# Windowed attention with a mixture of experts: the transposed scores as row-tiled products in bursts of four banks, without stacked copies

## The chip, the cores and the metric

One Trainium2 chip, 8 cores. Each core runs the same program on its own sequence of 1024 tokens by 256 features (the input is 8 x 1024 x 256). The metric is the device time of the slowest core, in microseconds (us).

## The reference

`x = x + attn(layernorm(x))`, then `x = x + ffn(layernorm(x))`, in fp32.

The attention is three levels of windowed self-attention, each with its own weights, 8 heads of 32 features, and windows of 128, 256 and 512 tokens that overlap by 64:

```
for level in range(3):
    stride = chunk - 64
    outs = [mha(cur[:, i:i + chunk], *params[level]) for i in range(0, L, stride)]
    cur = concatenate(outs, axis=1)[:, :L]; chunk *= 2
```

`mha` is q, k, v projections with bias, softmax of `q k^T / sqrt(32)`, the product with v, and an output projection. The feed-forward part is one shared and eight routed experts of hidden size 128; the router takes the best two of eight by sqrt(softplus(logit)).

## The kernel before, in words

Only tokens that reach the output are computed. That leaves 7 windows of 128 tokens (level 0), 4 of 256 (level 1) and 2 of 512 (level 2). A *unit* is as many windows as fill 512 columns, so each level has two units (level 0: 4 and 3 windows; level 1: 2 and 2; level 2: 1 and 1), and every unit has four *steps* (window, tile of 128 keys), but the second unit of level 0, which has three. Heads go in two groups of four (`hg`).

For each unit `attention_plan` (line 136) emits operations, in an order that every engine walks for its own part:

- `K`, `Q` (line 1034): a projection of four heads for all tokens of the unit, six matmuls in fp32r (high and low parts; `three_pass`, line 1004). ScalarE stores the high part in `pack` (line 699), VectorE the low part (line 806). Head g of the group lies in partitions 32g to 32g+31.
- `V` (line 1042): two tiles of values, 12 matmuls; ScalarE copies (line 704).
- `S` (line 1052): scores of the high parts of one head, with a contraction of 32 rows, one bank each. VectorE takes the row maxima (line 814) into `mx`.
- `MT` (line 1064): one transpose of all maxima of the unit; VectorE writes the negated rows in a high and a low part to `nm` (lines 821, 824), and the SP queue copies them (line 552) below the stacked operands.
- The stacked copies (lines 539 to 546): when the last `Q` of a unit is split, the SP queue issues 12 DMAs that copy `pack` to `stacked`, so that for each head K_hi, K_hi, K_lo lie in rows 0 to 95 of one operand and Q_hi, Q_lo, Q_hi in the other. Rows 96 and 97 are ones and the two parts of the negated maximum. GpSimd writes the ones (line 620). The next unit's `K` waits until these copies are done (line 695), and a unit's first scores wait for the copies and the rows (lines 1075, 1076).
- `ST` (line 1069): transposed scores of one step, one bank at a time, with a contraction of 98 rows: one matmul per head. Two banks (`st0`, `st1b`) alternate: matmul k waits for the exp of k-2 (line 1079). ScalarE takes the exp of a bank, 512 columns, to `probs` (line 718). A step is 1 such item in level 0, 2 in level 1, 4 in level 2.
- `PS`, `PV` (line 1086): the sums of probabilities and the products with v, four heads in four groups of 32 array columns, eight matmuls each (fp32 in two parts).
- `INV`, `NORM` (lines 826, 844): VectorE inverts the sums and normalises; GpSimd makes the low part of the next level's input (line 640).
- Fills: `PT`, `PB`, `PC`, `PR` (line 1121) prepare the folded weights and biases of levels 1 and 2 (in the trace: bias products line 1140, weight products line 1146), and the experts' operations lie beside the last unit's steps, at places that `place_tasks` picks.

`spaced` (line 87) spreads the next unit's `K`, `Q`, `V`, `S` over the present unit's items by prices, between positions in `SLOT`. Eight PSUM banks: `o` and `sum`, two for `ST`, and four (`a0`, `a1`, `f0`, `f1`) for the rest: attention operations rotate over all four until the first output projection (`OP`), fills over `f0`, `f1`, and over four when the first `OP`s are done (lines 334 to 349).

Of the kernel before, what the change touches and what calls it, by code (L numbers as in the profile page):

```python
# [40 lines left out]
class Level:  # L41


    def __init__(self, width, out_len):
        self.width = width
        self.stride = width - OVERLAP
        self.windows = -(-out_len // width)
        self.out_len = out_len
        self.tokens = (self.windows - 1) * self.stride + width
        self.ktiles = width // P  # L50
        self.heads_per_item = BANK // width
        self.items = 4 // self.heads_per_item
        self.per_unit = BANK // width
        self.units = [list(range(u, min(u + self.per_unit, self.windows)))
                      for u in range(0, self.windows, self.per_unit)]
# [19 lines left out]


# [10 lines left out]
def spaced(chunks, side, start, end):  # L87

    end = min(end, len(chunks))
    price = [PRICE.get(op[0], 0.5) for op in side]  # L90
    total, out, done, spent = sum(price), [], 0, 0.0
    for c, some in enumerate(chunks):
        out.append(list(some))
        room = total if c >= end - 1 else max(0, c - start + 1) * total / max(1, end - start)
        while done < len(side) and spent + price[done] / 2 <= room:
            out[-1].append(side[done])
            spent += price[done]
            done += 1
    return out


def ahead(levels, l, u):

    lev = levels[l]
    tiles = len(lev.steps(u))
    values = [("V", l, u, v) for v in range(0, tiles, 2)]
    out = [(kind, l, u, hg) for hg in range(2) for kind in "KQ"]
    if u:

        out, values = out + values, []  # L110
    for hg in range(2):
        chunks = -(-lev.unit_cols(u) // P // lev.heads_per_item)
        scores = [("S", l, u, hg, c, g) for c in range(chunks) for g in range(4)]
        half = len(scores) // 2
        out += scores[:half] + values[hg:hg + 1] + scores[half:]
    return out + [("MT", l, u)]


def weighted_sums(levels, l, u):

    lev, out, owed = levels[l], [], []
    for hg in range(2):
        steps = lev.steps(u)
        for j in range(len(steps)):
            items = [("ST", l, u, hg, j, i) for i in range(lev.items)]
            half = (len(items) + 1) // 2
            cut = 2 if len(owed) == 4 else 1
            for k, it in enumerate(items):
                out.append((owed[:cut] if k == half else []) + [it])
            out[-1] += owed[cut:] if len(items) > half else owed  # L130
            owed = [("PS", l, u, hg, j), ("PV", l, u, hg, j)]
        owed = [owed[0], ("INV", l, u, hg), owed[1], ("NORM", l, u, hg)]
    return out, owed


def attention_plan(levels, out_tiles):

    units = [(l, u) for l in range(len(levels)) for u in range(2)]
    prep = {l: [("PT", l), ("PB", l)] + [("PC", l, m, c) for m in range(2) for c in range(2)] for l in (1, 2)}
    fill = lambda ops: [("FILL", op) for op in ops]  # L140

    def preparing(kinds):
        level2 = {"PT": prep[2][:1], "PB": prep[2][1:2], "PC": prep[2][2:]}
        return [op for kind in kinds for op in level2.get(kind, [(kind,)])]

    plan = [("T1", 0), ("T1", 1)]
    first = ahead(levels, *units[0])
    one, two, done, past = START
    plan += first[:one] + fill(prep[1][:2]) + first[one:two] + fill(prep[1][2:done]) + first[two:]
    second = ahead(levels, *units[1])  # L150
    plan += second[:4] + fill(prep[1][done:past]) + second[4:6] + fill(prep[1][past:])
    for k, (l, u) in enumerate(units):
        chunks, owed = weighted_sums(levels, l, u)
        n = len(chunks)
        if k + 1 < len(units):
            side = second[6:] if k == 0 else ahead(levels, *units[k + 1])
            start, end, maxima = SLOT[k]
            parts = spaced(chunks, side[:-1], start, end)
            parts[min(maxima, n - 1)].append(side[-1])
            if k in LATER:  # L160
                kinds, start, end = LATER[k]
                extra = fill(preparing(kinds))
                parts = [a + b[len(c):] for a, b, c in zip(parts, spaced(chunks, extra, start, end), chunks)]
            for part in parts:
                plan += part
            plan += owed + fill(preparing(TRAIL.get(k, ())))
        else:
            for c, part in enumerate(chunks):
                plan += part
                if c == FIRST_OUT:  # L170
                    plan += [("OP", t) for t in range(0, out_tiles // 2, 2)]
                if c >= FIRST_OUT:
                    plan.append(("HOOK", 1.0))
            plan += owed + [("HOOK", None)]
            plan += [("OP", t) for t in range(out_tiles // 2, out_tiles, 2)]
            plan.append(("HOOK", None))
    return plan
# [4 lines left out]
SLOT = {0: (1, 6, 7), 1: (1, 7, 7), 2: (1, 15, 15), 3: (0, 14, 15), 4: (3, 30, 30)}  # L182
LATER = {2: (("PR", "PW1", "PWO", "PX"), 8, 13)}

TRAIL = {0: ("PC",), 1: ("PT", "PB")}


START = 14, -1, 4, 5

PRICE = dict(K=1.20, Q=1.20, V=2.20, S=0.90, MT=0.5, PC=1.0)  # L190


FIRST_OUT, EARLY_END, COVER_END = 4, ("W2", 0, 0, 0), ("W2", 0, 1, 1)
# [42 lines left out]
def place_tasks(tasks, hooks):  # L236
# [10 lines left out]
    for room in hooks:  # L247
        new = {}
        for i, (v, _) in best.items():
            for j in range(i, min(i + 6, len(tasks)) + 1):  # L250
# [31 lines left out]
def block_kernel(nc, x, winT, wout0, wout1, woutT, bins, bouts, wrT, ebias,  # L282
# [28 lines left out]
    a_items = [op for op in attn if op[0] in ("T1", "K", "Q", "V", "S", "MT", "OP")]  # L311
    a_no = numbered(a_items)
    a_act_no = numbered([op for op in a_items if op[0] == "V"])
    a_dve_no = numbered([op for op in a_items if op[0] != "V"])
# [4 lines left out]
    mt_no = numbered([op for op in attn if op[0] == "MT"])  # L319
    unit_no = {(l, u): l * 2 + u for l in range(NL) for u in range(2)}  # L320
# [13 lines left out]
    own, shared = {False: (0, 1), True: (2, 3)}, {False: (0, 1, 2, 3), True: (2, 3)}  # L334
    bank_no, last_in, latest, turn = {}, {}, {}, {False: 0, True: 0}
    for is_fill, op in steps:
        if op == ("OP", 0):
            shared = own
        key = op[:3] if op[0] == "W2" else op
        if (key in f_no or key in a_no) and key not in bank_no:  # L340
            ring = shared[is_fill]
            bank_no[key] = ring[turn[is_fill] % len(ring)]
            turn[is_fill] += 1
# [913 lines left out]
```

## Time and profile before

| | |
|---|---|
| three runs of the kernel, slowest core | 373.53, 374.52, 374.8 us; median 374.52 |
| profiled execution: span of its slowest core (7) | 372.3 us |
| spans of the eight cores | 365.1 to 372.3 us |
| mean granted TensorE clock, core 7 | 0.876 |
| busy: TensorE matmul, weight load | 326.9 us (88%), 214.3 us (58%) |
| busy: VectorE, ScalarE, GpSimd | 202.8 (54%), 126.9 (34%), 55.6 us (15%) |
| DMA: bytes, of these the stacked copies | 28.28 MB; 72 DMAs of 256 KB |

The profile is of one execution; of its own time the page gives the span, from the first to the last instruction of the slowest core, which is 2.2 us under the median of the runs. PE is TensorE, PEld its weight loads, DVE VectorE, ACT ScalarE, POOL GpSimd, SPq the queue of SyncE that issues DMAs. Matmuls overlap in the pipeline, so the distance from start to start tells more than a matmul's own duration. The granted clock is told as a share: 1.0 is 2.4 GHz, 0.5 is 1.2 GHz.

### The profile page before, as it was taken

What the parts mean: (1) busy time and instruction counts of PE and PEld (TensorE: products, weight loads), DVE (VectorE), ACT (ScalarE), POOL (GpSimd) and SP (SyncE); (2) the same over time, 40 slices, a digit from 0 to 9 for tenths busy, and PEclk for the clock granted to TensorE, in tenths of its full rate; (3) what the DMA queues carried; (4) which work ended last, traced back from release to release, by engine and by line L of the source; (5) the groups of instructions that cost most, each with busy time, mean ns of one, the idle gap of its engine ahead of it and who ended that gap; (6) DMA issues with size and microseconds to landing.
All of it is one profiled execution on the core that took longest, in us unless ns stands there. A gap on an engine that the chain in (4) does not pass through costs nothing.

```text
span 372.3 us, 5402 instructions; the slowest of 8 cores (365.1 to 372.3 us)
## 1 busy us (share of the span) xinstructions
PE 326.9 (88%) x2018; PEld 214.3 (58%) x2018; DVE 202.8 (54%) x447; ACT 126.9 (34%) x234; POOL 55.6 (15%) x65
## 2 busy tenths in 40 slices
PE   7298889999889979199796999989989999999896
PEld 2188567667688633165444643325256487878685
DVE  3954135528632297147953349763563648938270
ACT  1230142133104451043132554444646505424150
POOL 4800000110000010100101000931320142030300
PEclk9768786599857996589786999999969999999999
DMA  6709869003970693509600294000000000000000
GB/s 168 255 0 208 180 139 202 7 0 84 209 174 6 142 197 85 164 0 205 136 2 4 41 213 87 2 4 0 2 1 2 0 3 29 0 31 0 29 1 28
DMA packets 16268, 28.28 MB, mean 76 GB/s; under 512 B 3005, under 2 KB 10867, under 8 KB 16243
## 3 DMA queue, kind: packets, MB, share of 16 engines
q1 hardware_dynamic: 16243, 27.94, 33.6%
q8 instruction: 16, 0.26, 0.3%
q14 instruction: 9, 0.07, 0.1%
HBM read 7.78 MB, written 1.05 MB: 24 GB/s over the span
## 4 chain that ended last, share of the span: by engine, by line
PE 61%; DVE 15%; issue 12%; DMA 3%; POOL 3%; SPq 3%; ACT 2%; POOLq 0%; DVEq 0%; ACTq 0%
PE f L1009 9%; PE a L1009 9%; PE sum L1105 8%; PE o L1105 6%; PE st L1082 5%; DVE mx L814 5%; PE st1b L1082 5%; PE a L1060 3%; PE f L1146 3%; SPq L545 3%; PE f L1060 3%; DMA stacked<-pack 2%; PE a L1210 2%; DVE probs L783 2%; POOL cw L663 2%
## 5 line engine op out<-in xcount | busy, mean ns | idle before, releaser
L718 ACT ACTIVATE probs<-st 128x512 f32<-128x512 f32 (+2 forms) x55 | 32.2, 585 | 69.2 <-PE st L1082 69.0
L814 DVE TENSOR_REDUCE mx<-f 128x1 f32<-128x512 f32 (+3 forms) x58 | 37.0, 673 | 17.2 <-PE f L1060 12.7
L640 POOL TENSOR_TENSOR xt_lo<-o_n,xt_hi 128x512 fp32r<-128x512 f32 (+2 forms) x12 | 14.1, 1178 | 212.7 <-DVE xt_hi L851 212.7
L718 ACT ACTIVATE probs<-st1b 128x512 f32<-128x512 f32 (+2 forms) x55 | 32.1, 583 | 32.5 <-PE st1b L1082 32.5
L1082 PE MATMUL st<-stacked 98*128 98x256 f32 (+2 forms) x92 | 30.9, 406 | 13.3 <-issue 12.4
L814 DVE TENSOR_REDUCE mx<-a 128x1 f32<-128x512 f32 (+3 forms) x54 | 34.9, 673 | 13.7 <-PE a L1060 11.3
L1082 PEld LDWEIGHTS st<-stacked 98*128 98x128 f32 x92 | 17.0, 216 | 35.9 <-issue 19.6
L1105 PE MATMUL sum<-probs,ones 128*32 128x512 f32 (+4 forms) x368 | 36.2, 471 | 0.5 <-ACT probs L718 0.5
L1105 PE MATMUL o<-probs,v_sb 128*32 128x512 f32 (+4 forms) x368 | 34.9, 456 | 0.0
L1082 PE MATMUL st1b<-stacked 98*128 98x256 f32 (+2 forms) x92 | 29.3, 389 | 0.0
L1060 PE MATMUL a<-pack 32*128 32x256 f32 (+2 forms) x84 | 24.7, 400 | 3.4 <-DVE mx L814 2.4
L1060 PE MATMUL f<-pack 32*128 32x128 f32 (+2 forms) x100 | 24.0, 388 | 2.7 <-DVE mx L814 2.4
L1082 PEld LDWEIGHTS st1b<-stacked 98*128 98x128 f32 x92 | 16.6, 216 | 10.3 <-issue 8.3
L971 DVE SCALAR_TENSOR_TENSOR late<-late 128x256 f32<-128x256 f32 x36 | 15.1, 420 | 13.1 <-ACT late L764 12.9
L1060 PEld LDWEIGHTS a<-pack 32*128 32x128 f32 x84 | 12.4, 198 | 14.1 <-DVE mx L814 6.4
L663 POOL TENSOR_TENSOR cw<-sp,half 128x16 f32<-128x16 f32 x4 | 11.6, 2900 | 57.8 <-DVE sp L962 57.8
L1060 PEld LDWEIGHTS f<-pack 32*128 32x128 f32 x100 | 12.5, 200 | 12.0 <-DVE mx L814 5.8
L1146 PE MATMUL f<-late 128*128 128x512 f32 (+1 forms) x32 | 16.5, 667 | 3.1 <-DVE pack L806 2.5
L806 DVE SCALAR_TENSOR_TENSOR pack<-f,bcol,pack 128x512 fp32r<-128x512 f32 x8 | 6.0, 751 | 20.3 <-ACT pack L699 20.3
L1105 PEld LDWEIGHTS o<-probs,v_sb 128*32 128x32 f32 x368 | 9.8, 121 | 8.0 <-issue 4.8
L1105 PEld LDWEIGHTS sum<-probs,ones 128*32 128x32 f32 x368 | 7.9, 116 | 10.0 <-issue 5.9
L806 DVE SCALAR_TENSOR_TENSOR pack<-a,bcol,pack 128x512 fp32r<-128x512 f32 x8 | 6.0, 751 | 14.0 <-ACT pack L699 14.0
(249 smaller groups left out, 653.7 us busy)
## 6 DMA issues: line engine op xcount, KB each, us to landing
stacked<-pack SPq DMA_DIRECT2D x72, 256.0 KB, 6.0
late<-winT SPq DMA_DIRECT2D x3, 768.0 KB, 8.0
late<-rw SPq DMA_DIRECT2D x2, 512.0 KB, 5.0
late<-x SPq DMA_DIRECT2D x1, 1024.0 KB, 9.5
late<-rw SPq DMA_DIRECT2D x1, 1024.0 KB, 10.2
out<-late SPq DMA_DIRECT2D x4, 256.0 KB, 2.2
late<-woutT SPq DMA_DIRECT2D x3, 256.0 KB, 6.7
probs<-x SPq DMA_DIRECT2D x1, 512.0 KB, 3.6
```

The lines of the kernel that those rows point to most:

```text
L545: sy.dma_start(stacked[32 * r:32 * r + 32, :, u, g, :, :].bitcast(F32), pack[32 * g:32 * g + 32, kp:qp + 1:qp - kp, :, :]).then_inc(stack_ ...
L640: gp.tensor_tensor(xt_lo[:, hg, u * BANK:u * BANK + cu], o_n[:, 0:cu], xt_hi[:, hg, u * BANK:u * BANK + cu].bitcast(F32), ALU.subtract)\
L663: gp.tensor_tensor(cw[:, 0, :, :], sp[:, 5, :, :], half[:, :, :], ALU.pow).then_inc(cw_c, 1)
L718: ac.activation(dst, src, ACT.Exp, scale=SCALE).then_inc(exp_done, 1)
L806: ve.scalar_tensor_tensor(per_window(pack[:, lo, hg, 0:n], l, u).bitcast(F32R), windows(bk[:, :], l, u), bias, per_window(pack[:, hi, hg, ...
L814: ve.tensor_reduce(mx[:, u, m0:m0 + len(tiles)], bk[:, 0:len(tiles) * levels[l].width].rearrange("p (t k) -> p t k", t=len(tiles)), AX_X, ...
L971: ve.scalar_tensor_tensor(tanh, tanh, 1.0, hs[:, e, :], ALU.add, ALU.mult).then_inc(t1_done, 1)
L1009: last = te.matmul(dst, a(k), c(k), start=(n == 0), stop=(n == 3 * KD - 1))
L1060: last = te.matmul(bk[:, t * lev.width:(t + 1) * lev.width], pack[rows, Q_HI, hg, j * P:(j + 1) * P].bitcast(F32R), pack[rows, K_HI, hg, c ...
L1082: last = te.matmul(st_bank[(k - 1) % 2][:, c * lev.width:(c + 1) * lev.width], kst[u][:, g, hg, c0 + kt * P:c0 + (kt + 1) * P], qst[u][:, ...
L1105: last = te.matmul(dst[32 * g:32 * g + 32, col:col + qv], v_sb[:, u, j, 32 * h:32 * h + 32] if kind == "PV" else ones[:, :], pr[:, g, 0:qv ...
L1146: last = te.matmul(bk[:, 0:cn], wout_st[l - 1][:, k, m * P:(m + 1) * P], win_st[l][:, k, c0:c0 + cn], start=(k == 0), stop=(k == KD - 1))
```

## The change

- `stacked`, its DMAs, its waits and the memset of its ones rows are gone. `ST` now multiplies straight from `pack`: for each step three passes (K_hi Q_hi, K_hi Q_lo, K_lo Q_hi) of four heads, with a contraction of 32 rows, each head in its own row group and in its own bank, then one matmul with one row per head that adds the negated maximum: 16 matmuls for a step instead of 4.
- A *burst* is as many steps as fill the four banks (4, 2, 1 steps in level 0, 1, 2): 28 bursts in all. A burst waits until the exps of the burst before are done. ScalarE takes two banks at once, 1024 columns, two exps per burst.
- Maxima: `SP` does two heads at once in two neighbouring banks, one VectorE reduction of 1024 columns (56 for 112). `MT` is now once per group of heads and is four transposes; ScalarE copies the negated maxima (high part alone) for `ST`.
- PSUM: four banks `st` for bursts, two general ones `gen` for everything else until the last burst is issued (`SP` takes both). Ahead of the first burst and behind the last, all six are general.
- `pack`, `xt_hi`, `xt_lo` have two slots each (by unit, by level).
- The order is written out by hand, cell by cell (a cell is one burst); a cell is: `before`, its burst, `after`, the sums `PS` and `PV` of the burst ahead, `end`. The bias and weight products of level 1 move into the cells of level 0. Hooks for the experts' operations begin with cell 21.

The core of the diff:

```diff
+    first = ([("T1", 0), ("T1", 1)] + kq(0, 0, 0) + [("K", 0, 0, 1)] + S[0, 0, 0] + [("Q", 0, 0, 1)] + V[0, 0][:1]
+             + fill(("PT", 1)) + mt(0, 0, 0) + V[0, 0][1:] + kq(0, 1, 0) + S[0, 0, 1] + kq(0, 1, 1))
+    after[0] = mt(0, 0, 1)
+    end[0] = V[0, 1] + fill(("PB", 1)) + S[0, 1, 0] + mt(0, 1, 0)
+    end[1] = S[0, 1, 1] + mt(0, 1, 1) + fill(*prep[1][:2])
+    end[2] = fill(*prep[1][2:])
+    end[3] = kq(1, 0, 0) + S[1, 0, 0][:0]
+    gap = {4: ["SUMS"] + S[1, 0, 0][:2] + [("K", 1, 0, 1)] + S[1, 0, 0][2:] + [("Q", 1, 0, 1)] + V[1, 0] + mt(1, 0, 0)
+           + fill(("PT", 2), ("PB", 2))}
+    before[5], after[4] = S[1, 0, 1][2:3], S[1, 0, 1][:2]
+    after[5] = S[1, 0, 1][3:]
+    end[4] = kq(1, 1, 0)
+    end[5] = mt(1, 0, 1) + kq(1, 1, 1)
+    after[6] = S[1, 1, 0][:2]
+    end[6] = V[1, 1]
...
+    for k, (l, u, hg) in ((12, (2, 0, 1)), (16, (2, 1, 0)), (20, (2, 1, 1))):
+        pairs = S[l, u, hg]
+        after[k], before[k + 1], after[k + 1] = pairs[:2], pairs[2:3], pairs[3:4]
+        before[k + 2], after[k + 2] = pairs[4:5], pairs[5:6]
+        before[k + 3], after[k + 3] = pairs[6:7], pairs[7:8]
+        end[k + 3] = mt(l, u, hg)
...
-            for u in range(2):
-                gp.memset(kst[u][96:98, :, :, :].bitcast(F32), 1.0).then_inc(const_done, 1)
-                pool.wait_ge(const_done, 10 + u)
+            gp.memset(ones_r[:, :].bitcast(F32), 1.0).then_inc(const_done, 1)
...
+                    for pair in range(2):
+                        act.wait_ge(st_ready, k)
+                        cols = slice(pair * 2 * BANK, (pair + 1) * 2 * BANK)
+                        ac.activation(both(probs[:, (k - 1) % 2, cols]), both(st[:, cols]), ACT.Exp,
+                                      scale=SCALE).then_inc(exp_done, 1)
...
-                    wait(pe, exp_done, k - 2)
-                        last = te.matmul(st_bank[(k - 1) % 2][:, c * lev.width:(c + 1) * lev.width],
-                                         kst[u][:, g, hg, c0 + kt * P:c0 + (kt + 1) * P],
-                                         qst[u][:, g, hg, c0:c0 + lev.width], start=True, stop=True)
+                    wait(pe, exp_done, 2 * (k - 1))
+                    for s, (w, kt) in enumerate(lev.bursts(u)[b]):
+                        c0, qv = w * lev.width, lev.queries(lev.units[u][w])
+                        for n, (kp, qp) in enumerate(STACKED):
+                            for g in range(4):
+                                rows, c = slice(32 * g, 32 * g + 32), g * BANK + s * lev.width
+                                te.matmul(st[:, c:c + qv],
+                                          pack[rows, u, kp, hg, c0 + kt * P:c0 + (kt + 1) * P].bitcast(F32R),
+                                          pack[rows, u, qp, hg, c0:c0 + qv].bitcast(F32R), start=(n == 0), stop=False)
+                        for g in range(4):
+                            c = g * BANK + s * lev.width
+                            last = te.matmul(st[:, c:c + qv], ones_r[32 * g:32 * g + 1, :],
+                                             nm[32 * g:32 * g + 1, u, hg, c0:c0 + qv], start=False, stop=True)
```

## Rows read from the trace of the kernel before

**Rows 1.** The chain of waits, whole span: start us, length us, what
```profile
19.16 3.57 PE f L1009 x12
...
22.72 2.54 PE a L1009 x12
...
37.38 8.44 DMA stacked<-pack
...
148.01 8.93 issue
...
167.62 0.43 PE st1b L1082 x2
168.06 0.57 PE o L1105 x8
...
196.03 2.79 issue
```

**Rows 2.** The timeline of TensorE at the first scores: start us, length us, line, operation
```profile
54.00 0.75 PE L1082 MATMUL st<-stacked 98*128 98x128 f32 x4
```

**Rows 3.** The timeline of all engines, 0 to 19 us
```profile
7.74 7.11 POOL L620 MEMSET stacked<- 2x4096 f32 x2
7.79 7.87 DVE L783 TENSOR_SCALAR probs<-probs,mv,rs 128x256 f32<-128x256 f32 x4 [1.56 <-POOL rs L616]
...
9.91 1.48 ACT L681 ACTIVATE wl_hi<-late 128x1536 fp32r<-128x1536 f32 x1 [7.90 <-DMA bouts_sb<-bout]
...
15.58 1.74 DVE L786 TENSOR_TENSOR wl_lo<-late,wl_hi 128x1536 fp32r<-128x1536 f32 x1
```

**Rows 4.** Groups by line and form: count, busy us, mean ns, idle before
```profile
L718 ACT ACTIVATE probs<-st 128x512 f32<-128x512 f32 x50 | 29.8, 596 | 65.7 <-PE st L1082 65.4
...
L814 DVE TENSOR_REDUCE mx<-a 128x1 f32<-128x512 f32 x32 | 20.9, 683 | 8.0 <-PE a L1060 6.7 <-PE f L1060 1.3
...
L806 DVE SCALAR_TENSOR_TENSOR pack<-a,bcol,pack 128x512 fp32r<-128x512 f32 x8 | 6.0, 751 | 14.0 <-ACT pack L699 14.0
...
L699 ACT ACTIVATE pack<-f,bcol 128x512 fp32r<-128x512 f32 x8 | 5.5, 688 | 8.5 <-PE f L1009 8.5
...
L914 DVE TENSOR_SCALAR late<-late,mv,rs 128x256 f32<-128x256 f32 x8 | 2.9, 408 | 1.4 <-POOL rs L659 1.4
```

**Rows 5.** The timeline of TensorE in a step of level 2
```profile
215.80 1.07 PE L1105 MATMUL sum<-probs,ones 128*32 128x512 f32 x8
216.79 0.51 PE L1082 MATMUL st<-stacked 98*128 98x512 f32 x1
217.23 0.50 PE L1060 MATMUL a<-pack 32*128 32x512 f32 x1
```

**Rows 6.** The timeline of TensorE, maxima of level 0, 27.3 to 29 us
```profile
27.67 0.27 PE L1060 MATMUL a<-pack 32*128 32x128 f32 x1
27.68 0.27 PE L1060 MATMUL f<-pack 32*128 32x128 f32 x1
27.78 0.27 PE L1060 MATMUL a<-pack 32*128 32x128 f32 x1
```

**Rows 7.** The timeline of TensorE, maxima of level 1, 87.1 to 89 us
```profile
87.72 0.39 PE L1060 MATMUL a<-pack 32*128 32x256 f32 x2
87.73 0.39 PE L1060 MATMUL f<-pack 32*128 32x256 f32 x1
```

**Rows 8.** Groups by line: the weight products and bias products prepared for levels 1, 2
```profile
L1146 PE MATMUL f<-late 128*128 128x512 f32 (+1 forms) x32 | 16.5, 667 | 3.1 <-DVE pack L806 2.5
...
L1140 PE MATMUL f<-t0c,late 128*128 128x1 f32 x48 | 9.5, 331 | 0.7 <-DVE t0c L866 0.7
```

**Rows 9.** Busy time by stretch, the first bursts of level 1; then PEclk, DMA, GB/s
```profile
111.60:156.90 45.30, 33.99 (x246) 21.08 (x246) 23.57 (x41) 15.59 (x26) 2.54 (x2) 0.80 0.54 122
```

**Rows 10.** The timeline of TensorE, sums of level 0, 56.9 to 58 us
```profile
57.08 0.43 PE L1105 MATMUL sum<-probs,ones 128*32 128x128 f32 x8
57.32 0.40 PE L1105 MATMUL o<-probs,v_sb 128*32 128x128 f32 x8
```

More of the change, by code:

```diff
@@ L74, in steps, with bursts, chunks @@
         return [(w, kt) for w in range(len(self.units[u])) for kt in range(self.ktiles)]
+    def bursts(self, u):
+        steps = self.steps(u)
+        return [steps[b:b + self.per_burst] for b in range(0, len(steps), self.per_burst)]
+    def chunks(self, u):
+        n = self.unit_cols(u) // P
+        return [list(range(c, min(c + self.per_burst, n))) for c in range(0, n, self.per_burst)]
 def make_levels(seq, width0, n):
@@ L84, in make_levels @@
     return levels[::-1]
[L87 to L99, printed above, removed]
@@ L102, in ahead @@
[L102 to L116, printed above, removed]
@@ L119, in weighted_sums @@
[L119 to L133, printed above, removed]
@@ L136, in attention_plan @@
-def attention_plan(levels, out_tiles):
[L138 to L176, printed above, removed]
-    return plan
@@ L182, with pairs_of, values_of @@
[L182 to L193, printed above, removed]
+def pairs_of(levels, l, u, hg):
+    return [("SP", l, u, hg, c, p) for c in range(len(levels[l].chunks(u))) for p in range(2)]
+def values_of(levels, l, u):
+    return [("V", l, u, v) for v in range(0, len(levels[l].steps(u)), 2)]
@@ L249, in place_tasks @@
         for i, (v, _) in best.items():
[L250 removed]
+            for j in range(i, min(i + 9, len(tasks)) + 1):
                 w = v + price(room, tasks[i:j])
@@ L1057, in attn_op @@
                     pe.wait_ge(hi_done, hi_no[("Q", l, u, hg)])
[L1058 removed]
+                    for t, j in enumerate(lev.chunks(u)[c]):
                         c0 = j * P // lev.width * lev.width
[L1060 to L1062 removed]
+                        for i in range(2):
+                            rows = slice(32 * (2 * p + i), 32 * (2 * p + i) + 32)
+                            last = te.matmul(bk[:, i * BANK + t * lev.width:i * BANK + (t + 1) * lev.width],
+                                             pack[rows, u, Q_HI, hg, j * P:(j + 1) * P].bitcast(F32R),
+                                             pack[rows, u, K_HI, hg, c0:c0 + lev.width].bitcast(F32R),
+                                             start=True, stop=True)
@@ L1102, in attn_op @@
                     dst = o_bank if kind == "PV" else sum_bank
-                    for g in range(4):
-                        h = 4 * hg + g
-                        last = te.matmul(dst[32 * g:32 * g + 32, col:col + qv],
-                                         v_sb[:, u, j, 32 * h:32 * h + 32] if kind == "PV" else ones[:, :],
-                                         pr[:, g, 0:qv], start=(kt == 0), stop=(kt == lev.ktiles - 1))
+                    for s, (w, kt) in enumerate(lev.bursts(u)[b]):
+                        j, qv, col = b * lev.per_burst + s, lev.queries(lev.units[u][w]), w * lev.width
+                        for g in range(4):
+                            h, c = 4 * hg + g, g * BANK + s * lev.width
+                            last = te.matmul(dst[32 * g:32 * g + 32, col:col + qv],
+                                             v_sb[:, u, j, 32 * h:32 * h + 32] if kind == "PV" else ones[:, :],
+                                             probs[:, (k - 1) % 2, c:c + qv],
+                                             start=(kt == 0), stop=(kt == lev.ktiles - 1))
```

320 lines of the change are left out of this document (174 added, 146 removed).

## The prediction

> **What bounds the kernel now.** I read the cores first: all eight show 365.1 to 372.3 us, so one core's trace stands for the rest. The rows are of the slowest. Then the page's busy shares: TensorE is busy 88% of the span, VectorE 54%, ScalarE 34%, so TensorE's order of work, with what it waits for, is the time. Then the chain of waits, which shows where TensorE stood still [rows 1], and the timeline around each place.
>
> Three kinds of lost time are to be seen. First, waits for the stacked copies: the first projection starts at 19.16, twelve copies then go one after another through the SP queue, the last lands at 45.8 [rows 1], and the first scores run at 54.00 [rows 2]; later the same wait stands open for 8.93 and 2.79 us [rows 1]. Second, at the head VectorE's normalisation of x takes 7.87 us for four instructions beside GpSimd's 7.11 us memset of the ones rows in the copies [rows 3], while the same form takes 0.41 us each later [rows 4]. Third, alternation: a product of 512 columns is 0.21 us at 2.4 GHz, but a score alone between products of another shape holds 0.44 us (216.79 to 217.23) [rows 5].
>
> Do row groups run side by side? In the maxima two of 32 rows start 0.01 us apart and the next pair 0.11 us later [rows 6]; at 256 columns three start within 0.01 us [rows 7]. Four at once, each with its own bank, is the step beyond these rows. I take it as happening.
>
> **The change, term by term** (us, against the profiled span of 372.3; the median of the runs is 374.5, so 2.2 lie around it).
>
> Head. Without the memset the four normalisations cost 4 x 0.41 = 1.6 and end near 9.4. The split of the first weights is next late: ScalarE ends its half at 11.39, VectorE needs 1.74 [rows 3], then two halves of x near 0.7: first projection near 14.5 instead of 19.16. **-4.6** (0 to -5.5).
>
> First burst. From projection to scores there are now 34.8 us. In the new order TensorE has before its first burst eight projections, the first four 6.1 us [rows 1], the others, with fewer columns, 4.9 at most; two value products, 12 matmuls each, 2.0; four pairs of maxima 0.75 (four pairs at 0.11 and a start of 0.3); preparation and transposes 2. That is 20 with everything at its present, partly halved clock, 16 at the full one; I take 18.5, and 1.4 until the last projection has left the banks that the bursts need. 34.8 - 19.9 = **-15**.
>
> Moved work. What filled that wait is not gone: half of the bias products (9.5 / 2) and half of the weight products (16.5 / 2) [rows 8], 13 us, go into level 0's cells. At full clock they are 8; **+8**, ends 3 (the exp covers it) and 13.
>
> Copies' later waits: -8.9 - 2.8. In their place a burst that opens a cell waits for the copy of its transposed maxima, 0.6 on ScalarE and 0.3 around it, at three cells where nothing lies between: **-9**. The 72 copies themselves ran beside other work and are worth nothing more.
>
> Scores and sums. Level 2, a step: before 4 x 0.44 and two runs of 0.99 [rows 5] = 3.74. After: four quads at 0.22 and 0.3 for the change of shape, then one run of both sums, 1.95: 3.15. But all four banks are now one burst, and it can't start again before both exps: 1.2 + 0.2 + 2 exps. A 512-column exp is 0.60 [rows 4], a 1536-column copy 1.48 [rows 3], so 1024 columns are 1.04 and the floor is 3.5 (ends: 2 x 0.6 = 1.2 each, 3.8, a loss; or, where TensorE has side work, 3.15). I take 3.35: 16 x 0.4 = -6.4. Level 1, two steps: before 4 x 0.43 and 4 x 0.57 [rows 1] = 4.0, after 3.3: 8 x 0.7 = -5.6. Level 0, four steps of narrow products, whose loads set the 0.11: 4 x 0.5 = -2. Together **-14**.
>
> Maxima. 112 become 56 of double width. A reduction of 512 is 0.683 [rows 4]; one of 1024 lies between 1.16 (two thirds of the 1536-column subtraction [rows 3]) and 1.37; I take 1.2. In TensorE a pair costs 0.4 for two that cost 0.36 each, a small gain. But each pair takes both general banks. A pair straight after a pair waits 1.3 (0.27 pipeline, 1.2, less its own issue), 12 places by the new order; one beside a key or query product waits for the high half 0.69 and the low half 0.75 [rows 4] and the pipeline, 1.6, 8 places; one after a value or weight product 1.1, 9 places. Gross 38. The kernel before has some 20 of such waits, and about 6 fall where the burst waits for its exp anyway. **+12** (0 to +38).
>
> Transposed maxima: 12 times four transposes, between 0.4 and 0.8, for six single ones: **+5**. Expert work beside the last seven bursts had up to four banks, now two; a hidden product keeps its bank some 1.7 us: **+3** (0 to +8). The clock: before, 0.876 on average and 0.80 in a stretch where TensorE was busy 34 of 45 us [rows 9]; I leave it there, since fewer waits for copies and more for banks pull it both ways.
>
> Sum: -4.6 - 15 + 8 - 9 - 14 + 12 + 5 + 3 = -14.6; 372.3 - 14.6 + 2.2 = **360**.
>
> **A rule weighed.** Eight matmuls of the sums start within 0.24 us (57.08 to 57.32) [rows 10], 0.03 each, so a quad of four fits in 0.12. The Trainium skill (TensorE: Matmul & The Clock Gate, section "Wait — 56ns, not 53.3ns?") has about 62 ns per matmul where the sequencer's microcode decodes it. By that, which the row contradicts, the narrow bursts' 64 matmuls would take 4 us each in level 0 and the whole change would be an estimated 17 us dearer.
>
> **The rivals.**
> *Slower: the pair of banks.* Every pair of maxima holds both general banks until VectorE is done, and so do projections, values and experts between. If none of the 38 is covered and the kernel before's 20 were already hidden, TensorE waits 26 more: 360 + 26 = 386. For it: projections precede pairs in eight places, and VectorE's and ScalarE's latencies don't shrink. Against: four heads' maxima per cell leave a burst of 0.9 and sums of 1.95 as cover. It decides once TensorE's waits for maxima and halves exceed 26 us. The Trainium skill (TensorEngine Tiling, section "PSUM Bottleneck") warns the same way, that emptying the banks may bound a tiled array.
> *Slower: four in two rounds.* If only two row groups run at once, a quad costs double: 56 x 0.11 + 64 x 0.11 + 64 x 0.22 = 27: 387. Against: three at once [rows 7].
> *Faster by more.* If the waits for banks coincide with those for exps (-12) and the moved products fall into cells that wait for exps (-8): 340.
> *Nothing gained.* The waits for copies were only cover for other late work: 374.
>
> **How the numbers follow.** My sum 0.44 (352 to 371, with 0.02 each for no difference and for slower), faster by more 0.22, the banks 0.24, two rounds 0.06, nothing 0.04. Faster by over 0.3% (what a measurement here can tell, 1.1 us): 0.40 + 0.22 = 0.62. Same 0.06. Slower 0.02 + 0.24 + 0.06 = 0.32. The range takes in most of the fast rival and the centre of the slow ones: 334 to 388. The likeliest case alone has 352 to 371.
>
> **What would show it.** The first projection near 14.5 and the first burst near 34; no SP copies after 12 us; exps of 1024 columns near 1.04 in 56 instructions; four score products within 0.03 us, quads 0.11 (128 columns) and 0.22 (512) apart; a level 2 cell with two pairs near 4.0, without 3.4; reductions near 1.2; TensorE's waits for maxima and halves near 32 in all. Quads at double spacing, such waits above 45, or a mean clock under 0.82 would make the forecast wrong on the slow side; a level 2 of under 85 us on the fast one.

## The result, and the profile after

The changed kernel takes 420.11 us (median of 5 runs, 416.99 to 440.54), the kernel before on the same chip 374.29. The ratio is **1.121** (95%: 1.117 to 1.125): 12% slower, where 360 was predicted. Ratios, here and below, and the times given for runs 2 and 4 are from executions in which neither die was slowed at a lower clock; the other times are medians of all executions. The profiled execution has a span of 419.1 us on its slowest core.

The page, first its busy time, then TensorE's busy share and granted clock in 40 slices:

```profile
PE 328.7 (78%) x2612; PEld 224.7 (54%) x2612; DVE 192.3 (46%) x379; ACT 125.0 (30%) x192; POOL 48.1 (11%) x64
...
PE   6698779559597889565795668687837699999897
...
PEclk9698568958668988688589698986968669999999
```

TensorE is busy 328.7 us, as long as before (326.9), but 78% of the span instead of 88%. The span grew by 46.8 us, and TensorE's visible idle time by nearly as much. Its mean granted clock fell from 0.876 to 0.829. As these two traces show only two levels of the granted clock (1.0 and 0.5 of 2.4 GHz), the time at 1.2 GHz is 2 x span x (1 - mean clock): 92 us before, 143 after. "Half-clock time" means this sum from here on.

**The head did what was forecast.** The timelines of GpSimd, VectorE and TensorE, each a fence of its own:

```profile
10.23 0.20 POOL L597 MEMSET ones_r<- 128x128 f32 x1
```

```profile
6.90 1.41 DVE L758 BATCH_NORM_STATS2 st<-probs 128x6 f32<-128x256 f32 x4 [6.90 <-DMA probs<-x]
...
10.28 1.38 DVE L765 TENSOR_SCALAR probs<-probs,mv,rs 128x256 f32<-128x256 f32 x4 [1.56 <-POOL rs L594]
```

```profile
33.76 0.28 PE L1081 MATMUL st<-nm,ones_r 1*128 1x128 f32 x3
33.84 0.53 PE L1076 MATMUL st<-pack 32*128 32x128 f32 x12
```

The memset is 0.20 us for 7.11, the four normalisations 1.38 for 7.87 [rows 3]. In this execution x landed 2.5 us later than in the one before, so the first projection starts at 15.6. The first burst is under way at 33.8; its first exp starts at 35.3, that of before at 54.8: 19.5 us won, 19.6 forecast. **All of the loss lies behind it**: from the first exp to the end it was 317.5 us and is 383.8, 66 more, where the forecast's terms add up to 5.

**The products are as fast as hoped.** Groups by line, busy us, mean ns, and idle time before:

```profile
L798 DVE TENSOR_REDUCE mx<-gen 128x2 f32<-128x1024 f32 (+3 forms) x54 | 65.0, 1204 | 56.3 <-PE gen L1038 56.3
L699 ACT ACTIVATE probs<-st 128x1024 f32<-128x1024 f32 (+2 forms) x56 | 52.1, 983 | 71.5 <-PE st L1081 71.5
L1038 PE MATMUL gen<-pack 32*128 32x256 f32 (+2 forms) x168 | 32.0, 432 | 45.8 <-DVE mx L798 29.6
...
L1076 PE MATMUL st<-pack 32*128 32x512 f32 (+4 forms) x552 | 39.5, 367 | 4.2 <-issue 2.2
...
L1081 PE MATMUL st<-nm,ones_r 1*128 1x512 f32 (+4 forms) x184 | 21.9, 356 | 0.0
```

The reduction of 1024 columns is 1.204 us (1.2 forecast), the exp about 1.02. Single records show the four products of a quad starting at 264.824, .827, .831 and .834. The quads behind it are spread a little wider: in the next, the four start at 265.130 to 265.180. Quads of 128 columns are 0.11 us apart at full clock and quads of 512 columns 0.23, just as forecast.

**The time went into waits for the two general banks.** TensorE's waits by who ended them: us in all, times, longest:

```profile
PE gen L1038 <- DVE mx L798: 29.6, 24, 4.3
PE gen L1038 <- DVE pack L789: 10.6, 9, 1.6
PE gen L985 <- DVE mx L798: 8.5, 5, 3.2
PE gen L1185 <- POOL cst L647: 7.7, 3, 6.1
PE gen L1049 <- DVE mx L798: 3.7, 3, 1.4
```

All waits that end with a reduction (`mx`) or a low half (`pack`) are 55.5 us in 43 places. Before, they were 10.6 in 7; the longest of them:

```profile
PE f L1146 <- DVE pack L806: 2.5, 1, 2.5
PE f L1060 <- DVE mx L814: 2.4, 1, 2.4
PE a L1060 <- DVE mx L814: 2.4, 1, 2.4
PE f L1068 <- DVE mx L814: 1.9, 1, 1.9
```

The two cells of level 2 below show how; timeline of TensorE, first a cell with maxima, then one without:

```profile
264.82 0.98 PE L1076 MATMUL st<-pack 32*128 32x512 f32 x12 [0.73 <-issue]
265.60 0.45 PE L1081 MATMUL st<-nm,ones_r 1*128 1x512 f32 x4
265.83 0.41 PE L1038 MATMUL gen<-pack 32*128 32x512 f32 x2
267.61 0.50 PE L1038 MATMUL gen<-pack 32*128 32x512 f32 x2 [1.36 <-DVE mx L798]
268.04 1.06 PE L1101 MATMUL sum<-probs,ones 128*32 128x512 f32 x8
268.92 1.04 PE L1101 MATMUL o<-probs,v_sb 128*32 128x512 f32 x8
269.89 0.50 PE L1038 MATMUL gen<-pack 32*128 32x512 f32 x2
269.91 1.18 PE L1076 MATMUL st<-pack 32*128 32x512 f32 x12
270.71 0.61 PE L1081 MATMUL st<-nm,ones_r 1*128 1x512 f32 x4
273.45 0.79 PE L1038 MATMUL gen<-pack 32*128 32x512 f32 x2 [2.13 <-DVE mx L798]
...
296.85 0.98 PE L1076 MATMUL st<-pack 32*128 32x512 f32 x12
297.62 0.45 PE L1081 MATMUL st<-nm,ones_r 1*128 1x512 f32 x4
298.00 1.06 PE L1101 MATMUL sum<-probs,ones 128*32 128x512 f32 x8
298.88 1.04 PE L1101 MATMUL o<-probs,v_sb 128*32 128x512 f32 x8
300.10 0.98 PE L1076 MATMUL st<-pack 32*128 32x512 f32 x12 [0.17 <-ACT probs L699]
```

Without maxima a cell is 3.25 us (296.85 to 300.10; forecast 3.4). With them it is 5.09 (264.82 to 269.91; forecast 4.0). The second pair can't start before the reduction of the first has left the banks: 1.36 us. The pair at 273.45 waited 2.13, and VectorE's timeline says why:

```profile
269.29 0.71 DVE L811 STREAM_TRANSPOSE o_n<-sum 128x512 uint32<-128x512 uint32 x1
...
270.32 0.71 DVE L815 STREAM_TRANSPOSE rinv<-rcol 128x512 uint32<-128x512 uint32 x1
271.06 0.69 DVE L824 TENSOR_TENSOR o_n<-o,rinv 128x512 f32<-128x512 f32 x1
271.79 0.43 DVE L826 CAST xt_hi<-o_n 128x512 fp32r<-128x512 f32 x1
272.13 1.22 DVE L798 TENSOR_REDUCE mx<-gen 128x2 f32<-128x1024 f32 x1
```

The pair issued at 269.89 was ready by 270.4, but VectorE worked on the normalisation of the heads done before, and its reduction began at 272.13. The two banks that this pair held were the only general ones, so TensorE's next pair had nowhere to go. Last, busy time by stretch (span, TensorE, its weight loads, VectorE, ScalarE, GpSimd, then granted clock, DMA share, GB/s): the long gap of level 1, the end of the bursts with expert work beside them, and behind the last burst, where six banks are general.

```profile
77.00:104.00 27.00, 17.72 (x156) 15.26 (x148) 9.80 (x17) 3.59 (x6) 0.86 (x1) 0.72 0.06 16
...
302.00:338.00 36.00, 23.72 (x135) 15.27 (x132) 14.02 (x43) 12.86 (x23) 5.92 (x8) 0.72 0.00 1
338.00:419.10 81.10, 75.44 (x431) 58.87 (x429) 45.98 (x146) 23.37 (x51) 14.46 (x20) 0.98 0.04 14
```

In these two stretches with two general banks TensorE is busy 66% (17.72 of 27.0; 23.72 of 36.0) at a clock of 0.72. From 34 to 338 us, all of the time with two, it is busy 75% at 0.78; behind that, with six, 93% at 0.98.

### The profile page after: what moved, and what is told of

The parts are those of the page before. It is cut to its first block, busy times and chain, and to the rows that moved or that the text cites. A ratio compares the mean times of both kernels' runs of the same rounds, so it can differ in the third digit from the quotient of the medians.

```text
span 419.1 us, 6261 instructions; the slowest of 8 cores (409.0 to 419.1 us)
## 1 busy us (share of the span) xinstructions
PE 328.7 (78%) x2612; PEld 224.7 (54%) x2612; DVE 192.3 (46%) x379; ACT 125.0 (30%) x192; POOL 48.1 (11%) x64
## 4 chain that ended last, share of the span: by engine, by line
PE 59%; DVE 20%; issue 10%; ACT 4%; POOL 3%; DMA 2%; SPq 1%; POOLq 0%; DVEq 0%
PE gen L985 15%; DVE mx L798 10%; PE sum L1101 8%; PE o L1101 6%; PE gen L1038 6%; PE st L985 5%; PE st L1076 4%; PE gen L1144 3%; PE st L1208 3%; PE gen L1049 2%; POOL cw L639 2%; DVE pack L789 2%; DMA bouts_sb<-bout 2%; ACT pack L671 2%; PE gen L1138 1%
## 5 line engine op out<-in xcount | busy, mean ns | idle before, releaser
L798 DVE TENSOR_REDUCE mx<-gen 128x2 f32<-128x1024 f32 (+3 forms) x54 | 65.0, 1204 | 56.3 <-PE gen L1038 56.3
L699 ACT ACTIVATE probs<-st 128x1024 f32<-128x1024 f32 (+2 forms) x56 | 52.1, 983 | 71.5 <-PE st L1081 71.5
L1038 PE MATMUL gen<-pack 32*128 32x256 f32 (+2 forms) x168 | 32.0, 432 | 45.8 <-DVE mx L798 29.6
L1038 PEld LDWEIGHTS gen<-pack 32*128 32x128 f32 x168 | 17.0, 219 | 62.8 <-DVE mx L798 38.7
L1076 PE MATMUL st<-pack 32*128 32x512 f32 (+4 forms) x552 | 39.5, 367 | 4.2 <-issue 2.2
L1076 PEld LDWEIGHTS st<-pack 32*128 32x128 f32 x552 | 28.3, 216 | 8.8 <-issue 5.1
L1208 PE MATMUL st<-late 128*128 128x256 f32 x108 | 25.0, 383 | 0.0
L1208 PEld LDWEIGHTS st<-late 128*128 128x128 f32 x108 | 19.9, 190 | 4.9 <-issue 2.3
L1081 PE MATMUL st<-nm,ones_r 1*128 1x512 f32 (+4 forms) x184 | 21.9, 356 | 0.0
L985 PE MATMUL gen<-xt_hi,wl_hi 128*128 128x448 f32 (+1 forms) x32 | 16.1, 503 | 4.0 <-DVE mx L798 4.0
```

The lines of the kernel that those rows point to most:

```text
L699: ac.activation(both(probs[:, (k - 1) % 2, cols]), both(st[:, cols]), ACT.Exp, scale=SCALE).then_inc(exp_done, 1)
L798: ve.tensor_reduce(cols, bk.rearrange("p (g t k) -> p g t k", g=2, k=lev.width)[:, :, 0:n, :], AX_X, ALU.max).then_inc(a_dve, 1)
L985: last = te.matmul(dst, a(k), c(k), start=(n == 0), stop=(n == 3 * KD - 1))
L1038: last = te.matmul(bk[:, i * BANK + t * lev.width:i * BANK + (t + 1) * lev.width], pack[rows, u, Q_HI, hg, j * P:(j + 1) * P].bitcast(F32R ...
L1076: te.matmul(st[:, c:c + qv], pack[rows, u, kp, hg, c0 + kt * P:c0 + (kt + 1) * P].bitcast(F32R), pack[rows, u, qp, hg, c0:c0 + qv].bitcast ...
L1081: last = te.matmul(st[:, c:c + qv], ones_r[32 * g:32 * g + 1, :], nm[32 * g:32 * g + 1, u, hg, c0:c0 + qv], start=False, stop=True)
```

## The experiments

**The theory.** Four of the six PSUM banks now belong to the bursts. Everything else goes through two, so TensorE, which works in order, waits for VectorE and ScalarE to empty them, and in the same stretches its clock falls. **Rivals:** the order of the operations in the cells is bad; the experts' work came in too early; the new products or the lost copies cost something of themselves. Three of the runs start from the kernel before, the others from the changed one. Each was timed against the kernel before on its own chip (373.6 to 374.0 us there).

**1. Two banks alone, in the kernel before (b_twobanks).** Nothing else of the change is in it: no packing, no bursts, the same 2018 matmuls. From the first burst to the last normalisation its other operations take the two banks of the maxima:

```diff
-    own, shared = {False: (0, 1), True: (2, 3)}, {False: (0, 1, 2, 3), True: (2, 3)}
+    own, shared = {False: (0, 1), True: (0, 1)}, {False: (0, 1, 2, 3), True: (2, 3)}
...
-            bank_no[key] = ring[turn[is_fill] % len(ring)]
+            bank_no[key] = min(ring, key=lambda n: (used[n], n))
```

> The kernel before, but from the first scores on, everything that is neither scores nor sums (projections, values, maxima, fills, experts) gets two PSUM banks instead of four; order, products and copies unchanged. Theory of the banks: TensorE's waits for maxima and for halves of q and k rise by 20 us or more and the time by 15 to 40 us. Rival (the loss lies in the bursts, the double-width maxima or the clock): at most 6 us slower.

Measured: 420.81 us, ratio 1.124 (1.117 to 1.132), 47 us and as much as the change lost. That the two agree so closely is partly luck: the changed kernel also wins 19.5 us at the head and loses 66 behind it. The page's busy line; then, by stretch, some 95 us inside level 2, here and, in the third fence, in the kernel before:

```profile
PE 368.0 (88%) x2018; PEld 229.0 (55%) x2018; DVE 207.0 (50%) x447; ACT 126.9 (30%) x234; POOL 55.6 (13%) x65
```

```profile
200.00:293.00 93.00, 86.22 (x357) 35.28 (x356) 43.51 (x73) 28.06 (x49) 14.07 (x5) 0.69 0.17 35
```

```profile
198.80:294.60 95.80, 91.47 (x494) 43.72 (x498) 51.29 (x123) 48.90 (x92) 20.85 (x15) 0.93 0.17 34
```

In stretches of about the same length TensorE gets 357 matmuls done for 494, at a clock of 0.69 for 0.93, and is "busy" 93% all the same. So the share of busy time doesn't show this loss: its visible idle time is 45.9 us (before 41.3), its half-clock time 170 us (before 92). Since both kernels issue the same matmuls in the same order, their starts can be subtracted one by one. The split of the 45 us more depends on where an operation is taken to begin and at which of two neighbouring starts the clock is read: 9 to 15 us lie at the first matmul of an operation while both kernels are at full clock (waits for a bank), 19 to 37 at such first matmuls where this kernel is at 1.2 GHz and the one before at 2.4, 8 to 14 inside operations with the same difference of clock, and -9 to 1 in the rest. So at least 9 are waits and at least 8 are clock, and the largest part can't be told apart. Two points of the expectation were missed: the loss is above its 15 to 40 us, and the waits for maxima and halves that the profile shows rose from 10.6 to only 15.2, not by 20 or more.

**2. Three banks (b_threebanks).** The same with `(0, 1, 2)`.

> The kernel before with three PSUM banks instead of four (or two) for everything but the bursts and the sums. Theory (the number of banks through which TensorE's products leave sets the time): between four (374) and two (421), and nearer to four if each bank that is taken costs more than the one before: 380 to 395, half-clock time 105 to 135 us. Rival (what cost b_twobanks its 47 us was the other order in which its banks are taken, not their number): as b_twobanks or nearly, over 410. If it is below 377 only the last bank counts.

Measured: 385 us (383.11 and 387.79), ratio 1.030 (1.020 to 1.040). Four banks, three, two: 374, 385, 421. The first bank taken away costs an estimated 11 us, the second 35. The way in which banks are picked is that of b_twobanks, so it is the number that counts. What this run's clock did is left open.

**3. Short reductions (a_narrow).** The changed kernel, in which VectorE takes the maxima over 32 keys of each window instead of all, and the exponentials' argument is a 64th:

```diff
-                                     bk.rearrange("p (g t k) -> p g t k", g=2, k=lev.width)[:, :, 0:n, :],
+                                     bk.rearrange("p (g t k) -> p g t k", g=2, k=lev.width)[:, :, 0:n, 0:32],
```

> The changed kernel, with maxima over 32 keys per window instead of all (and exps of a 64th of the argument, so that they stay finite): the products and the banks are the same, a reduction falls from 1.20 to about 0.3 us. Theory of the banks (TensorE waits 43 us for maxima that hold both general banks): 25 to 45 us less than the changed kernel, so 375 to 395. Rival (exps, experts and half clock set the time; the wait only moves): at most 12 us less.

Measured: 377.70 us, ratio 1.009 (1.005 to 1.013). Group of the reduction, and TensorE's longest kinds of waits:

```profile
L798 DVE TENSOR_REDUCE mx<-gen 128x2 f32<-128x64 f32 (+3 forms) x54 | 14.1, 260 | 55.7 <-PE gen L1038 55.7
```

```profile
PE gen L1038 <- DVE mx L798: 11.3, 14, 3.3
PE gen L1038 <- DVE pack L789: 10.3, 8, 1.6
```

0.94 us less in each of the reductions gives back 42 of the 46 us lost. The wait for `mx` at L1038 falls from 29.6 to 11.3, that for `pack`, whose work wasn't touched, stays. This also bounds the change as it is ordered here, with two general banks: with maxima that cost next to nothing it only draws level with the kernel before. What the same edit would give in the kernel before was not measured; its visible waits for maxima are 7.8 us in all.

**4. Maxima of one head a bank (a_onebank).** Each pair is split into two operations of one bank and 512 columns, 112 reductions as before:

```diff
-    return plan
+    return [one for op in plan for one in ([op[:5] + (2 * op[5] + i,) for i in range(2)] if op[0] == "SP" else [op])]
...
-            if op[0] == "SP":
+            if False:
...
-                        for i in range(2):
-                            rows = slice(32 * (2 * p + i), 32 * (2 * p + i) + 32)
+                        for i in range(1):
+                            rows = slice(32 * p, 32 * p + 32)
```

> The changed kernel with each pair of maxima as two single ones: one head, one bank, a reduction of 512 columns, so that a bank is free 0.68 us after its product and not 1.20. Two general banks as in the change. If taking both banks at once is what hurts, 10 to 25 us less than the changed kernel. If two banks are too few however they are taken: within 8 us.

Measured: 392.82 us in one execution, 27 us under the changed kernel and a little more than the 10 to 25 expected; there is no interval for it. In the other three, of 402.14 to 405.07 us, every core whose mean clock is at least 0.856, as all are in this one, took 385.8 to 392.4 us, so the one time is not an accident. The profile is of this execution: TensorE's waits for `mx` in all are 19.3 us for 43.1. Two single banks can alternate, TensorE writing one while VectorE reads the other; a pair that holds both can't. The wider reduction saves VectorE 0.15 us a pair (1.20 against 2 x 0.68 here) and holds both banks for all of its 1.20. So more than half of the 46 us lost goes away when no maxima take both banks at once, and of all the variants that compute the whole attention from the changed kernel this is the fastest.

**5. Bursts of two heads on two banks (a_half).** 56 half bursts, with four general banks; each row group is still 32 rows, but only two work at once:

```diff
-        gen = ctx.enter_context(nc.psum_tensor("gen", [P, 2 * BANK], F32))
-        st = ctx.enter_context(nc.psum_tensor("st", [P, 4 * BANK], F32))
+        gen = ctx.enter_context(nc.psum_tensor("gen", [P, 4 * BANK], F32))
+        st = ctx.enter_context(nc.psum_tensor("st", [P, 2 * BANK], F32))
...
-                            for g in range(4):
-                                rows, c = slice(32 * g, 32 * g + 32), g * BANK + s * lev.width
+                            for g in (2 * h, 2 * h + 1):
+                                rows, c = slice(32 * g, 32 * g + 32), g % 2 * BANK + s * lev.width
```

> The changed kernel with the banks shared out the other way: bursts of two heads on two banks (56 half bursts, the second behind the sums of the maxima's cover), and four general banks, as the kernel before has. The products of a burst take twice as long, since two row groups run at once instead of four. Theory of the banks: the general banks are worth more than the second pair of row groups: 15 to 50 us less than the changed kernel (370 to 405), TensorE's time at half clock back under 120 us. Rival (row packing is what carries the kernel): no faster than the changed kernel.

Measured: 404.99 us, ratio 1.080 (1.074 to 1.086). The score products' groups:

```profile
L1078 PE MATMUL st<-pack 32*128 32x512 f32 (+4 forms) x552 | 74.8, 384 | 8.9 <-ACT probs L701 4.0 <-issue 2.2 <-DVE pack L791 1.8
...
L1083 PE MATMUL st<-nm,ones_r 1*128 1x512 f32 (+4 forms) x184 | 35.6, 370 | 0.0
```

TensorE's visible idle time falls from 87 to 39.9 us, as with four banks before, but the scores' busy time rises from 39.5 and 21.9 to 74.8 and 35.6: with two row groups at work each product's slot serves two heads. The four-fold packing and the banks come out of the same six. Half-clock time did not go back under 120 us, as was expected: it is 140 on the profiled core, and 102 to 140 over the eight.

**6. Half bursts with single maxima (a_halfone), and with short reductions (a_halfnarrow).** The edits of 5 and 4, and of 5 and 3, together.

> The changed kernel with bursts of two heads on two banks, so that four banks are left for the rest, and with the maxima of one head a bank in reductions of 512 columns. Theory (banks, and how long VectorE holds each): the two gains measured one by one, 15 and 17 to 25 us, add at least in part: 380 to 392, TensorE's idle time under 40 us, half-clock time under 115 us. Rival (twice as many bursts, each with its waits, are what is left, and each of the two edits removes the same waits): 395 to 405. A third reading, that the rows of four products were the gain all along: below 370.

> The changed kernel with bursts of two heads on two banks and the maxima taken over 32 keys a window instead of all (the exponentials' argument is a 64th, so that they stay finite). Theory: with four banks left and reductions of 0.27 us neither of the two shortages is there: 355 to 372, below the 378 of short reductions alone. Rival (half bursts cost what they give once the maxima are short): 378 or more, with bursts of two heads slower by their doubled waits.

Measured: 403.73 us, ratio 1.077 (1.071 to 1.083), and 389.11, ratio 1.041 (1.034 to 1.049). The gains of 4 and 5 don't add, against the theory's forecasts of 380 to 392 and 355 to 372: with four banks, single maxima have next to nothing left to remove (403.7 for 405.0), as the first rival said. And once the maxima hold a bank briefly, half bursts are a loss: 403.7 against the 392.8 of single maxima alone, and 389.1 against the 377.7 of short ones, 11 us each. So what a_half showed as 15 us is the difference of two larger ones: an estimated 26 for two more banks, less 11 for the lost packing.

**7. The order of the cells (a_spread).** The second pair of maxima of a cell of levels 1 and 2 stands between the two sums instead of straight after the first, and so do the projections of the last unit:

```diff
-        after[k], before[k + 1], after[k + 1] = pairs[:2], pairs[2:3], pairs[3:4]
+        after[k], mid[k], before[k + 1], after[k + 1] = pairs[:1], pairs[1:2], pairs[2:3], pairs[3:4]
...
-        plan += owed
+        cut = next((i for i, op in enumerate(owed) if op[0] == "PV"), 0)
+        plan += owed[:cut] + mid.get(k, []) + owed[cut:]
```

> The changed kernel with another order: second pairs of a cell between PS and PV instead of straight behind the first, and projections of level 2's second unit between PS and PV instead of just ahead of a pair (10 places). By my sum each such wait is 1.1 to 1.6 us, 8 to 15 us in all; with the half clock that the waits bring somewhat more. Rival: the waits only move: within 4 us.

Measured: 419.66 us, ratio 1.123 (1.120 to 1.126), so nothing gained, where 8 to 15 us were expected. TensorE's visible idle time is 84.6 us for 87.1, that for `mx` 44.1 for 43.1: the waits moved to other places and stayed as long. So they are not a matter of pairs that stand one behind the other; whatever comes next needs one of the same two banks.

**8. The experts' work out of the cells (a_late).** All of it stands behind the last cells:

```diff
-    steps = merged(plan, place_tasks(tasks[:cut], hooks[:-2]) + [tasks[cut:cover], tasks[cover:]])
+    steps = merged(plan, [[], tasks[:cover], tasks[cover:]])
```

> The changed kernel, with no expert work beside the bursts: all of it follows the last burst, where six banks are free. If the experts' chain on two banks beside the last seven bursts is a loss of its own (the last two exps lie 15 us apart), the bursts end 30 us earlier and the time falls by 8 to 20 us. Rival: the chain of the first group (router, top two, softplus, transposes) is then exposed behind the bursts and costs as much: within 5 us, or slower.

Measured: 420.76 us, ratio 1.121 (1.116 to 1.127); the 8 to 20 us of the expectation did not come, and its rival held. The bursts end 31 us earlier (last exp at 303.1 for 333.9), but the experts' chain of small operations, which had run beside them, now stands alone; stretch, and one of its waits:

```profile
304.00:338.00 34.00, 17.39 (x79) 12.63 (x80) 15.67 (x52) 6.67 (x15) 6.89 (x10) 0.57 0.00 0
```

```profile
311.69 1.08 PE L1166 MATMUL st<-ident,late 128*128 128x128 f32 x4 [5.63 <-DVE late L886]
```

TensorE is busy 17.39 of 34 us at a clock of 0.57. So the place of the experts is not the cause, and what they cost in the cells they would cost behind them.

**9. The memset put back (a_memset), and moved alone (b_memset).** In the changed kernel, two GpSimd memsets of 2x4096 at their old place, into two rows of `pack`, which ScalarE overwrites afterwards and waits for; in the kernel before, one line:

```diff
+            pool.wait_ge(xn1, LT0)
             for u in range(2):
                 gp.memset(kst[u][96:98, :, :, :].bitcast(F32), 1.0).then_inc(const_done, 1)
```

> The changed kernel with two memsets of 2 x 4096 on GpSimd at the place where the kernel before had them (into rows of pack that are written again later). If they stretch VectorE's normalisation, its four instructions take about 7.9 us instead of 1.4, the first projection starts 4 to 6 us later and the time rises by 2 to 7 us. Rival: within 1.5 us.

> The kernel before, with GpSimd's 7 us memset of the ones rows held back until VectorE has normalised x. If the memset is what stretched the four normalisations from 0.41 to 1.97 us each, they take 1.6 to 1.8 us in all, the first projection starts 4 to 5 us earlier and the time falls by 3 to 5 us (ratio 0.987 to 0.992). Rival: the wait for the stacked copies or another wait behind it swallows the gain: within 1 us.

Measured: 424.13 us, ratio 1.138 (1.132 to 1.145), for the first, by the ratios 1.5% over the changed kernel; the first projection moves from 15.6 to 21.4. For the second **368.25 us, ratio 0.981 (0.976 to 0.987)**: faster than both kernels, and by more than the 3 to 5 us expected. Timelines of VectorE and of GpSimd in it:

```profile
8.06 1.38 DVE L784 TENSOR_SCALAR probs<-probs,mv,rs 128x256 f32<-128x256 f32 x4 [1.57 <-POOL rs L616]
```

```profile
9.57 7.07 POOL L621 MEMSET stacked<- 2x4096 f32 x2 [1.62 <-DVE probs L784]
```

This part of the gain needs none of the rest of the change: the memset has only to start after the normalisation. The first projection is at 15.7 for 19.2 [rows 1], the first exp at 51.5 for 54.8, and half-clock time falls from 92 to 78 us with it. The head's 3.4 us are shown; what the rest of the gain comes from is not.

## Why the prediction was wrong, by its steps

*Head -4.6, first burst -15.* Held in their sum: 19.5 of 19.6 at the first exp.

*Row groups, exps, reductions; the rule that was weighed.* Held: quads of 0.11 and 0.23, 1.02, 1.20. A cell of level 2 without maxima is 3.25 us, less than the 3.35 taken and than the 3.5 that the sum had named as its floor. With quads at 0.11 the 62 ns for each matmul play no part in this kernel, as the row of the sums had said.

*Copies' later waits -9.* Held as far as the profile tells: the score products' waits that it can only call "issue", as those for the copies [rows 1], were 12.4 us in three places and are 2.2 in three.

*Behind the first exp.* The terms gave +5, the profile +66. It splits so: TensorE's time without work rose from 31.7 to 80.9 us (+49; the windows from the first burst on). Half-clock time there rose from 72 to 137 us, but some of it is idle and already counted; TensorE's busy time at half clock rose from 61 to 112 us. If all of that work goes at the clock's pace, half of the rise is what the clock cost, an estimated +25. The rest, the estimated work at equal clock, is then -8 (forecast: -14 + 8 + 5 = -1). So the work itself came out a little better than I had it, and two terms sank the forecast.

*Maxima +12: the step that failed.* The sum was 38 gross, less 20 that the kernel before was said to have and 6 hidden behind exps. The price of one wait was right (1.3 us on average, forecast and measured). The number of places was not: 43 and not 29, so the gross is 55.5 us, 17.5 more. The netting was not right either: the profile of before shows only 10.6 us of such waits, no row had shown 20, and nothing shows the 6 as saved. The net is +45, 33 more than the term. The upper end that I had written beside it, +38, was the better value. The rival *pair of banks* (0.24, 386) named the mechanism, and its threshold of 26 us was passed; it counted the 38 in full, but 45 net came and it priced no clock. Runs 1 to 4 show the mechanism: in the kernel before, two banks cost 47 us by themselves and three 11; in the changed one, reductions of 0.26 us give 42 back and single maxima 27.

*The clock "I leave it there": failed as well.* It was held at 0.876 since two effects pulled it both ways; it fell to 0.829 (+25 us, an estimate). Of the two marks that I had set for the slow side, the waits ("above 45") were passed, the clock ("under 0.82") was not quite reached. The rows to read had been there: in [rows 9] a stretch with TensorE busy for 75% had 0.80. A change that adds waits in 29 places had to be priced with more of that clock.

*Experts on two banks +3.* a_late doesn't isolate this term. The stretch 302 to 338 of the changed kernel, 36 us with 12 idle, suggests several times 3, but how much of that is the experts' stays open. The terms +8 (moved work) and +5 (transposed maxima) are not told apart by any run.

*Rivals.* Four in two rounds is ruled out by the quads; nothing gained and faster by more fell with the sum. The Trainium skill's warning (TensorEngine Tiling (Array Packing), section "PSUM Bottleneck"), that after packing the array the emptying of PSUM may become the limit, fits this trace: 55.5 us of waits for VectorE's reductions and low halves. As VectorE is busy for only 46% of the span, it is how long and how many banks are held that limits, not how much VectorE has to do.

*What stays open.* How much of the loss is wait and how much clock (most of run 1's 45 us can't be told apart), and how far the clock falls because of the waits. Less waiting and less half-clock time go together in some runs: 143 us in the changed kernel, 113 in a_onebank, and in a_narrow 99, beside 33 us at a granted clock of 0.81 that only that run's profile shows. But a_half has the idle time of the kernel before and 140 us at half clock. And within one execution the clock moves while the waits don't. Two of the eight cores of a_halfone:

```profile
core 3: 400.1 us, clock 0.829
...
core 5: 391.4 us, clock 0.852
```

Core 3 waits 15.2 us for maxima and halves and core 5 15.4, but they have 137 and 116 us at half clock; over all eight cores each us at half clock goes with 0.4 us of span. Idle time in all is 40 to 42 us on every core. So a lower clock goes with time that the waits don't account for, and the waits alone don't set the clock. What else does stays open.

## What to carry to other kernels

Count PSUM banks as a resource with a price before giving them to a faster form: for every operation that TensorE issues, ask when its bank is emptied, by whom and what stands ahead of that on the emptying engine, count every place, and take the waits gross; net them only against waits that the trace of before shows as waits. Don't let one operation take all the banks that the rest has, even where it saves an instruction. Where a change adds many short waits to TensorE, put a clock term in the sum. And try the cheap part of a large change (here one wait ahead of a memset, -1.9%) alone before the expensive one.

## What the runs showed of the hardware

- A GpSimd memset can hold up VectorE altogether. In the kernel before, the two memsets start at 7.74 and 11.30 and take 3.51 and 3.54 us; VectorE's first two normalisations start within 0.05 us of them and take 3.61 and 3.68, the other two 0.41 each; without a memset beside them four take 1.38. The Trainium skill (SBUF — State Buffer, section "Who interferes with whom") calls the port pair that the two engines share an exclusive lock, held for the whole instruction; this trace agrees.
- Four products in four row groups with four banks start within 0.01 us of each other after a wait (264.824 to 264.834) and within 0.05 in the middle of a burst. Products of one row cost the slot of products of 32: quads of either kind are 0.11 us apart at 128 columns and 0.23 at 512, at full clock.
- The profile's busy share can hide waits for banks: with two banks in the kernel before, TensorE is 88% busy as ever, and 12% slower. Distances from start to start and the granted clock show it.
- Cores that run the same program in the same execution get different clocks: 0.829 to 0.852 in a_halfone, with spans of 400.1 to 391.4 us, at visible waits for maxima and halves of 15.0 to 15.4 us on all eight.
